# A selective scan with experts on one core: delta spread by DMA instead of TensorE, a fourth bank of du, and another order behind the last scan

## The edit

Delta no longer goes through TensorE from the third step on. VectorE's delta rows are written to DRAM (128 KB for each half element), and for every step one DMA reads 8 rows of 4 KB sixteen times each, 512 KB, into one of five step buffers; ScalarE's exp works in place there. The loads are issued by SyncE four steps ahead. The split in three bf16 parts and the trip through DRAM are kept for du alone, so their tiles are half as large. delta_ps has one bank, du_ps four, TensorE is 3 banks ahead and ScalarE 4. Residual, normalize, logits and choice of an element, and its experts, come one or two banks later. In front of the last element's chain stand fewer of the third element's experts, the sums of the third element's tiles (fold_late, combine) are moved behind the last scan, and the last element's normalization and its masks are made on VectorE (only the power stays on GpSimd).

```diff
-PE_AHEAD = 2
-ACT_AHEAD = 2
-DA_RING = 4
-DU_RING = 3
+PE_AHEAD = 3
+ACT_AHEAD = 4
+DA_STEPS = 5
+LOAD_AHEAD = 4
+DU_RING = 4
...
-           ("high", -18), ("rest", -17), ("mid", -12), ("low", -9))
-PREPARE_1 = (("c_rep", 0), ("dt0", 0), ("dt1", 0), ("soft", 0), ("delta", 3), ("high", 4), ("rest", 5), ("mid", 7),
-             ("low", 8))
+           ("high", -18), ("out", -16), ("rest", -17), ("turn0", -16), ("gather0", -14), ("mid", -12), ("low", -10),
+           ("turn1", -10), ("gather1", -8), ("turn2", -7), ("gather2", -5))
+PREPARE_1 = (("c_rep", 0), ("dt0", 0), ("dt1", 0), ("soft", 0), ("delta", 3), ("high", 4), ("out", 4), ("rest", 5),
+             ("turn0", 5), ("gather0", 6), ("mid", 7), ("turn1", 8), ("low", 8), ("gather1", 9), ("turn2", 10),
+             ("gather2", 11))
 
 Z_AT = (("z_exp", 6), ("z", 13))
 
-FINISH = (("gate", 3), ("yt", 4), ("residual", 4), ("normalize", 6), ("xt", 7), ("logits", 9), ("choose", 9))
-UNITS_FROM = 10
-UNITS_IN = 13
+FINISH = (("gate", 3), ("yt", 4), ("residual", 5), ("normalize", 7), ("xt", 8), ("logits", 10), ("choose", 11))
+FINISH_2 = (("gate", 3), ("yt", 4), ("residual", 5), ("normalize", 6), ("xt", 7), ("logits", 9), ("choose", 10))
...
+UNITS_FROM = 12
+UNITS_IN = 14
+UNITS_FROM_2 = 11
+UNITS_IN_2 = 13
 FINISH_LAG = 4
 
-AHEAD = (("yt", 3), ("residual", 1), ("normalize", 2), ("xt", 0), ("logits", 1), ("choose", 1))
+AHEAD = (("yt", 1), ("residual", 0), ("xt", 3), ("logits", 0), ("choose", 0))
...
+                if summed_late(b, unit // NE):
+                    sums += extra(b, unit)
+                else:
+                    at[bank] += extra(b, unit)
             else:
-                left += here
+                left += [("expert", b, unit)] + extra(b, unit)
...
+        count = 0
+        while count < ahead:
+            count += left[0][0] == "expert"
+            tail.append(left.pop(0))
+        tail.append((name, b))
+        if name == "residual":
+            tail += [sums.pop(0), ("normalize", b)] if sums else [("normalize", b)]
+        if name == "xt":
+            tail += sums
...
+        turn = nc.dram_tensor("turn", (NB, PARTS, H, P, L), BF16).ap()
+        delta_rows = nc.dram_tensor("delta_rows", (NB, H, STRIP, NJ, L), F32).ap()
...
+        vals_rest = sb("vals_rest", [P, H, L])
+        parts = sb("parts", [P, 2, PARTS, H, L], BF16)
+        stack = sb("stack", [PARTS * STRIP, 2, H * NJ, L], BF16)
+
+        da = sb("da", [P, DA_STEPS, NJ * L])
...
+        delta_ps = pb("delta_ps", [P, 1, BANK])
...
+            def send(b, n, hs):
+                sp.wait_ge(vals_done, parcels(b, n))
+                for h in range(hs.start, hs.stop):
+                    sp.dma_start(delta_rows[b, h].rearrange("q j l -> j q l"), vals[:, 0, h]).then_inc(
+                        sent_out[parcels(b, n) - 1], 16)
+
+            def spread_delta(step):
+                b, s = divmod(step, SB)
+                h, k = divmod(s, NK)
+                sp.wait_ge(sent_out[h if b == 0 else parcels(b) - 1], 16 if b == 0 else 16 * H)
+                if step >= DA_STEPS:
+
+                    sp.wait_ge(scanned, NU * (step - DA_STEPS + 1))
+                rows = delta_rows[b, h, k * GC:(k + 1) * GC].rearrange("c (n j) l -> c n (j l)", n=1)
+                sp.dma_start(da[:, step % DA_STEPS, :], rows.broadcast_to([GC, NS, NJ * L])).then_inc(
+                    spread_in[step % DA_STEPS], 16)
+
+            def turn_part(b, n, hs, part):
+                sp.wait_ge((high_done, mid_done, low_done)[part], parcels(b, n))
+                sp.dma_start(turn[b, part, hs].rearrange("h p l -> p h l"),
+                             parts[:, b % 2, part, hs]).then_inc(turned_out[part], 16)
...
+            for n, hs in enumerate(halves_of(0)):
+                send(0, n, hs)
+                turn_part(0, n, hs, 0)
+                for step in range(max(DIRECT, n * NK), min((n + 1) * NK, DA_STEPS)):
+                    spread_delta(step)
+                for part in range(1, PARTS):
+                    gather_part(0, n, hs, part - 1)
+                    turn_part(0, n, hs, part)
+                gather_part(0, n, hs, PARTS - 1)
...
+            every = slice(0, H)
+            for bank, tasks in enumerate(SCHEDULE):
+                step = bank // NU + LOAD_AHEAD
+                if bank % NU == 0 and DA_STEPS <= step < STEPS:
+                    spread_delta(step)
                 for task in tasks:
-                    if task[0] == "low":
-                        turn_parts(task[1])
+                    if task[0] == "out":
+                        send(task[1], 0, every)
+                    for part in range(PARTS):
+                        if task[0] == f"turn{part}":
+                            turn_part(task[1], 0, every, part)
+                        if task[0] == f"gather{part}":
+                            gather_part(task[1], 0, every, part)
...
-                nc.gpsimd.tensor_tensor(vals_rest[:, :, hs], vals[:, :, hs], parts[:, b % 2, 0, :, hs],
+                nc.gpsimd.tensor_tensor(vals_rest[:, hs], vals[:, 1, hs], parts[:, b % 2, 0, hs],
...
+                if b == NB - 1:
+                    pool.wait_ge(x1_last, 1)
+                    nc.gpsimd.tensor_tensor(rstd2[:, b, :], var_eps2[:, b, :], v("power")[:, 0:NT],
+                                            ALU.pow).then_inc(x1_rstd, 1)
+                    return
...
-                act.wait_ge(delta_ready, m + 1)
-                if m >= DA_RING:
-
-                    act.wait_ge(scanned, m - DA_RING + 1)
+                step = m // NU
+                if step < DIRECT:
+                    act.wait_ge(delta_ready, m + 1)
+                elif m % NU == 0:
+                    act.wait_ge(spread_in[step % DA_STEPS], 16 * spreads_before(step))
                 for j in range(JB):
                     at = m % (NU * SB) * JB + j
                     cols = slice(j * L, (j + 1) * L)
-                    ins = nc.scalar.activation(da[:, m % DA_RING, cols], delta_ps[:, m % 2, cols], ACT.Exp,
-                                               scale=a_neg[:, at:at + 1])
+                    ins = nc.scalar.activation(da_of(m)[:, cols], delta_ps[:, 0, cols] if step < DIRECT else da_of(m)[:, cols],
+                                               ACT.Exp, scale=a_neg[:, at:at + 1])
...
-                nc.scalar.activation(parts[:, b % 2, 0, :, hs], vals[:, :, hs], ACT.Copy).then_inc(high_done, 1)
+                nc.scalar.activation(parts[:, b % 2, 0, hs], vals[:, 1, hs], ACT.Copy).then_inc(high_done, 1)
...
+                link(last)
+                nc.vector.tensor_scalar(var_eps2[:, b, :], moments2[:, b, :, 1], EPS, None, ALU.add).then_inc(x1_last, 1)
+
+            def normalize_last(b):
+                if b < NB - 1:
+                    return
+                dve.wait_ge(x1_rstd, b + 1)
+                for t in range(NT):
+                    await_read(dve, "xt", b - 1, t)
+                    nc.vector.tensor_scalar(xn[:, t, :], x1[:, b, t, :], moments2[:, b, t, 0:1], rstd2[:, b, t:t + 1],
+                                            ALU.subtract, ALU.mult).then_inc(xn_done, 1)
...
+                link(nc.vector.tensor_copy(top_f[:], top_at[:, :, 0:2]))
+                iota = v("iota").rearrange("p (a e) -> p a e", a=1).broadcast_to([P, NT, NE])
+                for m, place in ((mask0, 0), (mask1, 1)):
+                    last = nc.vector.tensor_tensor(m[:], iota, top_f[:, :, place:place + 1].broadcast_to([P, NT, NE]),
+                                                   ALU.is_equal)
+                link(last)
+                nc.vector.tensor_tensor(mask[:, b], mask0[:], mask1[:], ALU.add).then_inc(masks_done, 1)
...
-                    return nc.tensor.matmul(bank, spread[:, k, :], stack[:, b % 2, which, strips, :], start=True,
+                    return nc.tensor.matmul(bank, spread[:, k, :], stack[:, b % 2, strips, :], start=True,
...
+                if m >= NU * DIRECT:
+                    return
+                if m >= 1:
+
+                    pe.wait_ge(da_ready, m)
+                spread_into(m, delta_ps[:, 0, :], 0).then_inc(delta_ready, 1)
```

More of the change, by code:

```diff
@@ L76 @@
 PREPARE = (("dt_lo", -26), ("b_rep", -25), ("c_rep", -24), ("dt0", -22), ("dt1", -22), ("soft", -20), ("delta", -19),
-           ("high", -18), ("rest", -17), ("mid", -12), ("low", -9))
-PREPARE_1 = (("c_rep", 0), ("dt0", 0), ("dt1", 0), ("soft", 0), ("delta", 3), ("high", 4), ("rest", 5), ("mid", 7),
-             ("low", 8))
-Z_AT = (("z_exp", 6), ("z", 13))
-FINISH = (("gate", 3), ("yt", 4), ("residual", 4), ("normalize", 6), ("xt", 7), ("logits", 9), ("choose", 9))
-UNITS_FROM = 10
-UNITS_IN = 13
+           ("high", -18), ("out", -16), ("rest", -17), ("turn0", -16), ("gather0", -14), ("mid", -12), ("low", -10),
[3 more added lines that the diff above has]
+             ("gather2", 11))
+Z_AT = (("z_exp", 6), ("z", 13))
```

(121 more changed lines are left out.)

## The computation

```python
# four batch elements b, 256 positions l, 256 channels e, 16 states n, 8 experts
z = layernorm(x); u = silu(causal_conv4(in_proj(ctx)))
dt_lo, B, C = split(x_proj(u))                      # 8, 16 and 16 rows
delta = softplus(dt_proj(dt_lo) + dt_proj_b)        # 256 channels x 256 positions
for l in positions:
    state = state * exp(delta[l] * A) + (delta[l] * u[l]) * B[l]      # 256 x 16
    y[l] = sum_n(state * C[l])
x = x + tanh(g0) * ((y + D * u) * silu(z)).T
xn = layernorm(x)
top2 = the two largest of xn @ gate_w + gate_b
x = x + tanh(g1) * mean over top2 of relu(xn @ expert_w[e] + expert_b[e])
```

## The kernel as it stood

| | before |
|---|---|
| median of the timed runs | 245.85 us |
| profiled execution, its time / span | 246.11 us / 244.2 us |
| busy: TensorE, VectorE, ScalarE, GpSimd | 189.2, 178.9, 131.7, 127.8 us |
| VectorE busy from 30 to 195 us | 138.7 of 165 us |
| TensorE busy / granted clock, 60 to 75 us | 8.30 of 15 us / 0.52 |
| TensorE busy / granted clock, 155 to 168 us | 13.00 of 13 us / 1.00 |
| end of the last bank's scan | 202.1 us |
| four matmuls of an expert at 212.86 us (TensorE without a break before them) | 1.03 us |
| stretch from 0 to 30 us, bytes moved by DMA | 113 GB/s |

### Its profile

The page is one execution under the profiler, slowest core; times in us unless marked ns, Lnnn a source line. Parts: engine busy times, 40 slices in busy tenths (PEclk is TensorE's granted clock), DMA queues, the critical chain, the costliest instruction groups (busy, mean ns, idle before and its releaser), DMA issues.

```text
span 244.2 us, 2798 instructions
## 1 busy us (share of the span) xinstructions
PE 189.2 (78%) x880; PEld 104.3 (43%) x880; DVE 178.9 (73%) x279; ACT 131.7 (54%) x290; POOL 127.8 (52%) x110
## 2 busy tenths in 40 slices
PE   3775993398449777993976799999679973969994
PEld 1232861034001334551443346556325651648882
DVE  0697669979999794899997849987876587224244
ACT  2559584398344567773572853675493550242452
POOL 0303654197709478760993999799299340024000
PEclk9976899559555579999799657999955997786999
DMA  7600349303410302200004005000000000000000
GB/s 227 230 0 0 105 131 306 109 0 86 129 43 0 85 3 60 69 4 1 0 15 136 0 3 150 0 0 24 0 1 0 24 1 21 0 0 0 24 21 21
DMA packets 17214, 12.42 MB, mean 51 GB/s; under 512 B 1736, under 2 KB 16560, under 8 KB 17072
## 3 DMA queue, kind: packets, MB, share of 16 engines
q1 hardware_dynamic: 15872, 11.14, 15.3%
q10 hardware_dynamic: 1328, 1.10, 1.4%
HBM read 8.03 MB, written 4.19 MB: 50 GB/s over the span
## 4 chain that ended last, share of the span: by engine, by line
PE 45%; DVE 21%; issue 13%; POOL 10%; ACT 9%; DMA 1%; SPq 0%; DVEq 0%; POOLq 0%; ACTq 0%
PE work L984 16%; DVE state L756 7%; PE work L883 6%; PE y_ps L943 4%; DVE du_ps L747 4%; PE du_ps L899 3%; POOL state L495 3%; PE delta_ps L899 3%; PE work L982 3%; PE work L970 2%; PE delta_ps L875 2%; PE du_ps L902 2%; DVE sp_fix L725 1%; ACT da L537 1%; DVE conv L705 1%
## 5 line engine op out<-in xcount | busy, mean ns | idle before, releaser
L495 POOL TENSOR_TENSOR state<-state,c_rep 128x1024 f32<-128x1024 f32 x31 | 74.8, 2416 | 53.7 <-DVE state L756 53.6
L756 DVE TENSOR_TENSOR_SCAN state<-da,du_ps 128x512 f32<-128x512 f32 x64 | 77.3, 1209 | 0.0
L984 PE MATMUL work<-ew,xnt 128*128 128x256 f32 x256 | 72.9, 417 | 0.0
L537 ACT ACTIVATE da<-delta_ps,a_neg 128x256 f32<-128x256 f32 x128 | 53.4, 470 | 33.3 <-PE delta_ps L899 30.9
L638 ACT ACTIVATE relus<-work,mask 128x256 f32<-128x256 f32 x64 | 30.1, 473 | 50.2 <-PE work L984 44.2
L747 DVE TENSOR_TENSOR du_ps<-du_ps,b_rep 128x512 f32<-128x512 f32 x64 | 43.9, 685 | 15.1 <-PE du_ps L899 10.4
L984 PEld LDWEIGHTS work<-ew,xnt 128*128 128x128 f32 x256 | 49.0, 213 | 10.2 <-issue 1.4
L899 PE MATMUL du_ps<-stack,spread 96*128 96x512 bf16 x60 | 28.0, 467 | 26.5 <-DVE state L756 23.5
L943 PE MATMUL y_ps<-state,gather 128*32 128x256 f32 x256 | 25.6, 480 | 5.0 <-DVE state L863 3.7
L899 PE MATMUL delta_ps<-stack,spread 96*128 96x512 bf16 x60 | 28.3, 471 | 0.0
L899 PEld LDWEIGHTS du_ps<-stack,spread 96*128 96x128 bf16 x60 | 6.8, 113 | 43.1 <-DVE state L756 34.0
(11 more groups left out here) (92 smaller groups left out, 216.0 us busy)
## 6 DMA issues: line engine op xcount, KB each, us to landing
turn<-parts SPq DMA_DIRECT2D x9, 256.0 KB, 2.6
stack<-turn SPq DMA_DIRECT2D x18, 128.0 KB, 2.9
ew<-ew_in SPq DMA_DIRECT2D x1, 2048.0 KB, 8.6
xs<-x_in ACTq DMA_DIRECT2D x1, 1024.0 KB, 7.9
out<-x SPq DMA_DIRECT2D x8, 128.0 KB, 1.7
turn<-parts SPq DMA_DIRECT2D x6, 128.0 KB, 2.0
stack<-turn SPq DMA_DIRECT2D x12, 64.0 KB, 2.1
ctx<-ctxt SPq DMA_DIRECT2D x2, 256.0 KB, 4.6
```

The costliest lines, as they stand in the source:

```text
L495: nc.gpsimd.tensor_tensor(strips, strips, c_wide, ALU.mult).then_inc(scaled, 1)
L537: ins = nc.scalar.activation(da[:, m % DA_RING, cols], delta_ps[:, m % 2, cols], ACT.Exp, scale=a_neg[:, at:at + 1])
L756: nc.vector.tensor_tensor_scan(state[:, m // NU % RING, cols], da[:, m % DA_RING, :], du_ps[:, m % DU_RING, :], 0.0, ALU.mult, ALU.add).th ...
L984: ins = nc.tensor.matmul(ps, xnt[:, b, t, k, :], ew[:, k, cols], start=False, stop=(k == 1))
```

## Timing with the edit

Run time went up by 2.4%.

The changed kernel took 252.09 us, the median of four runs, against 246.28 us of the kernel before beside them: 1.0235 times as long, with an interval of 1.0129 to 1.034. The profiled execution took 251.07 us, its span was 249.3 us.

What follows compares the result with a forecast made beforehand. VectorE's scans were taken to set the pace up to about 202 us, TensorE's experts behind the last scan. Gains of 5, 5, 6 and 4 us made 20, of which 15 were left: 231 us, 220 to 241.

Steps and rivals of the forecast that it cites:

- strongest way to a slower kernel: Step loads on one queue arrive late, 1 us wait per scan step, 30 us more, about 261 us; slower outcome 0.08.
- waits on logits and on the turned y: In the loop, residual and choice one bank later take half of VectorE's 5.4 and 4.9 us waits: 5 us.
- the third element's sums: Moved out of the loop, they save VectorE's waiting and work and TensorE's wait ahead of the last scaling: 6 us.
- the tail: Behind the last scan, a shorter chain and more experts behind the logits gain 4 us net of one more expert.
- The term for du's wait: In the loop, one more du bank and TensorE's halved spreading take half of VectorE's 10.4 us wait: 5 us.

Runs made afterwards that it cites:

- the second part alone: The kernel before with only the new order of the schedule, late sums and new tail, delta staying on TensorE: 227.8 us, 0.928 times the kernel before.

## Review

### Why the prediction was wrong

The kernel was forecast at 231 us, faster by 15, and became slower, 252.09 for 246.28 us. One step failed, and it outweighed the rest.

**The failed step: the step loads were priced as nothing.** The forecast's sum of gains had no term for the 30 loads of 512 KB, and no reason why they should cost nothing. They appeared only in its strongest way to a slower kernel, which took 4.6 us for a load and 1 us of wait for each scan step, 30 us in all, with a chance of 0.08 for any slower outcome. Those sizes were about right: the rates while loads ran, 121 to 150 GB/s, give 3.5 to 4.3 us for one, and the loads cost 28 us in all. The way was another. Thirty loads make 105 to 130 us of transfers in a loop of some 180 us, and the wait did not fall evenly on the scans. In the first two elements it fell on du's trip through DRAM as well, three parts out and back with SyncE waiting at every turn, which goes over the DMA engines too. In the first element a part sent off behind two loads took 9.9 us to land, where none took over 2.2 us before; in the later elements the median was 7.2 us instead of 2.6. TensorE waited 20.8 us for the stack instead of 3.1, VectorE 26.0 us for du instead of 10.4. And while SyncE stood at the trip, later loads went out late: ScalarE waited 47.2 us for them, once for 14.4.

**Main cause, as the runs show it.** The bytes of the step loads, at a DMA share of one half, cost 28 us: the same kernel with loads of 64 KB instead of 512 KB, and every issue and wait in place, took 223.96 us against 252.09. About half of that was the shape of the loads. Reading 8 rows 16 times kept the DMA share at 0.50; reading 16 rows 8 times brought it to 0.86 to 1.02 and the kernel to 238.4 us. How much of the 28 us came over the slower trip of du and how much straight from late loads, no run separates. The loss lies at the beginning: the scan of bank 4 started 5.2 us later than before, that of bank 16 18.9 us and that of bank 28 22.6 us later. From bank 28 on the changed kernel was the faster one, though the same loads went on; why they cost nothing more there is not shown.

**What it was not.** Not the new order and tail: with these alone the kernel took 227.8 us, 0.928 of the time before. Not mainly the place in SyncE's queue: with the loads issued by ScalarE on its own queue du's parts still took 7.4 us to land, and the times of 244.28 to 250.29 us leave open a gain of 2 to 8 us, not of 28. Not the 2 MB of experts' weights in front of two loads: loaded at the start, they left the kernel at 250.28 us.

**What was right.** The terms for waits on logits and on the turned y (5 us), for the third element's sums (6 us) and for the tail (4 us) add up to 15 us, and the part of the change that they belong to, run alone, gained 17. There VectorE waited 0.8 us for logits instead of 11.9 and 2.9 us for the turned y instead of 9.7. The last scan ended 11.8 us earlier (11 were forecast for the loop), and the stretch behind it was 35.5 us instead of 42.1 (4 were forecast). One thing holds up the end with the second part alone and in the changed kernel alike: the third element's masks come late from GpSimd, and its experts stand in front of the last sums over the states on TensorE. In the changed kernel (start, us, instruction, idle before and its releaser):

```profile
208.19 0.23 POOL L528 TENSOR_TENSOR mask<-mask 128x16 f32<-128x16 f32 x1
...
208.45 2.32 DVE L827 TENSOR_TENSOR_SCAN state<-da,du_ps 128x512 f32<-128x512 f32 x2
...
208.98 0.28 PE L1078 MATMUL work<-eb_rows,ones 128*128 128x256 bf16 x1 [3.75 <-ACT relus L707]
...
216.32 1.07 PE L1039 MATMUL y_ps<-state,gather 128*32 128x256 f32 x16
...
217.46 0.69 DVE L835 TENSOR_TENSOR ctx<-y_ps,gate_z 128x512 f32<-128x512 f32 x1 [5.36 <-PE y_ps L1039]
```

The last two scans are done by 210.77 us; TensorE waits 3.75 us in front of an expert for ScalarE, which waits for the masks; the last sums start at 216.32 us, and VectorE idles 5.36 us for them. With the second part alone the masks stood here:

```profile
184.32 0.22 POOL L484 TENSOR_TENSOR mask<-mask 128x16 f32<-128x16 f32 x1
```

From the masks to the end of the span it is 40.9 us in the changed kernel and 41.3 us with the second part alone. So the changed kernel's loss against that one lies before the masks, and not in its tail.

**The term for du's wait.** One bank more for du was to take 5 us off VectorE's wait; the wait grew by 15.6, as du's trip was in the way. Where the loads were an eighth as large it was 8.5 us, against 14.3 with the second part alone and three banks, and that kernel was about 4 us faster.

### To carry to other kernels

Idle DMA engines are no proof that a transfer is free: multiply the load's time by their number, compare it with the stretch, and look for what else goes over DMA there and is waited for. Here a short transfer was slowed by the bulk in flight beside it on a queue of its own (7.4 us) as on the shared one (7.2 us). A load's outermost dimension belongs in the estimate: here 8 rows left the DMA share at 0.50, and 16 rows brought it to 0.86 to 1.02. And a change of several parts should be measured in its parts: here one gained 17 us and the other cost more than that.

### What the runs showed of the hardware

Loads that repeat 8 rows ran at a DMA share of 0.50 and 121 to 150 GB/s, loads that repeat 16 rows at 0.86 to 1.02 and 223 to 245 GB/s, with the same bytes into the same 128 partitions. Transfers of 128 KB beside loads of 8 rows landed in 7.2 us on the same queue and in 7.4 us on another one, in 5.7 us beside loads of 16 rows, and in 2.3 us when the loads of 8 rows were an eighth as large (medians of nine).
